# A transformer layer on one core: a third row buffer for weight units, ScalarE's queue for their transfers, down tiles copied to their place, weight pieces spread

### What does this kernel compute?

```python
h = weight[x] + 2.0 * (lora_A[x] @ lora_B)                    # (2, 1024, 512)
q, k, v = split(layernorm(h) @ W_qkv.T)
att = softmax(causal(q @ k.T / sqrt(32)))
h = h + (att @ v) @ W_out.T
# feed-forward: rows of x and of W are scaled to +-448 and rounded to fp8
def qlinear(qx, sx, sc, W, idx):
    Wr = W[:, idx]
    w_scale = max(abs(Wr), axis=1) / 448.0
    return (qx * sx) @ (fp8(Wr / w_scale) * w_scale).T * sc
g = qlinear(quant(layernorm(h)), w_gate)[:, down_reorder_index]
u = qlinear(quant(layernorm(h)), w_up)[:, down_reorder_index]
h = h + qlinear(quant(silu(g) * u), w_down)
```

### What does the change do?

- `unit_rows` has three buffers in place of two; `unit_rounded` moves to a tile of its own; the separate tile `attnT` is gone, and GpSimd normalises `out_copy` in place. ScalarE's next copy into it waits for the store of the last.
- The loads of down units, the stores of gate/up units and the loads of the feed-forward weights are issued on ScalarE's queue, no longer on SyncE's, and at other slots.
- Turned down tiles are copied by ScalarE straight to `wdT`; their staging, store and reload through DRAM are gone. `wguT` and `wdT` change places in memory.
- The pieces `w` stand in slots 11, 13, 15, 17 (15 to 18 before), the unit stages in the slots below.
- The embedding part keeps six hidden tiles in place of three.

```diff
@@
-    wdT_dram = nc.dram_tensor("wdT_scratch", (I_FF, D), BF16, kind="Internal").ap()
@@
-        wdT, srow, attn_in = parts(xT[:, :, :, :].rearrange("p a k n -> p (a k n)").bitcast(F32),
-                               NI * D // 2, NF * P, LOADS * KC * P)
-        wguT, woT = parts(late, KC * I_FF, KC * D)
+        wguT, attn_in = parts(xT[:, :, :, :].rearrange("p a k n -> p (a k n)").bitcast(F32),
+                              KC * I_FF, LOADS * KC * P)
+        wdT, woT, srow = parts(late, NI * D // 2, KC * D, NF * P)
@@
-    attnT = sb("attnT", [P, 2, C])
+    unit_rounded = sb("unit_rounded", [P, 2, 2 * D], BF16)
-    EMBS, HIDS, LROWS = 4, 3, 4
+    EMBS, HIDS, LROWS = 4, 6, 4
@@
-    unit_rows = late[:, 0:2 * WIDE].rearrange("p (u n) -> p u n", n=WIDE)
+    ROWS = 3
+    unit_rows = late[:, 0:ROWS * WIDE].rearrange("p (u n) -> p u n", n=WIDE)
@@
-    W_SLOT = 15
+    W_SLOTS = [11, 13, 15, 17]
@@
-    UNIT_AT = {"g": [{"load": -14, "max": 3, "bar": 8, "round": 11, "turn": 20},
-                     {"load": 4, "max": 9, "bar": 13, "round": 17, "turn": 28},
-                     {"load": 13, "max": 18, "bar": 20, "round": 50, "turn": 58}],
-               "d": [{"load": -14, "max": 3, "bar": 9, "round": 12, "turn": 20},
-                     {"load": 4, "max": 8, "bar": 14, "round": 17, "turn": 28},
-                     {"load": 13, "max": 18, "bar": 20, "round": 50, "turn": 58}]}
+    UNIT_AT = {"g": [{"load": -20, "max": 3, "bar": 8, "round": 11, "turn": 20},
+                     {"load": -16, "max": 5, "bar": 13, "round": 16, "turn": 28},
+                     {"load": 5, "max": 15, "bar": 20, "round": 50, "turn": 57}],
+               "d": [{"load": -20, "max": 3, "bar": 8, "round": 11, "turn": 20},
+                     {"load": -16, "max": 4, "bar": 13, "round": 16, "turn": 28},
+                     {"load": 5, "max": 15, "bar": 20, "round": 50, "turn": 57}]}
@@
-                half[34].append((None, "feed", 0))
+                half[24].append((None, "feed", 0))
+                half[36].append((None, "feed", 1))
+                ORDER[i][40].append((None, "wo", 0))
@@ gpsimd
-            if k >= 2:
-                pool.wait_ge(unit_rounded_made, k - 1)
+            if k >= ROWS:
+                pool.wait_ge(unit_rounded_made, k - ROWS + 1)
@@
-            if i >= 1:
-                pool.wait_ge(attn_stored[c], i * 16)
-            pool.tensor_tensor(attnT[:, c, :], out_copy[:, :], rdenom[:, :], ALU.mult
+            pool.tensor_tensor(out_copy[:, :], out_copy[:, :], rdenom[:, :], ALU.mult
                                ).then_inc(attn_made, 1)
@@ scalar
+        def load_unit(k):
+            _, n, part = UNITS[k]
+            begin, end = PARTS[part]
+            if k >= ROWS:
+                act.wait_ge(unit_rounded_made, k - ROWS + 1)
+            act.dma_start(unit_rows[:, k % ROWS, 0:end - begin], w_down[n * P:(n + 1) * P, begin:end]
+                         ).then_inc(down_in[k % ROWS], 16)
+
+        def store_unit(k, n):
+            _, at, _ = UNITS[k]
+            freed(act, n)
+            act.dma_start(wguT_dram.rearrange("p k (y n) -> p (k y) n", y=2)[:, :, at * P:(at + 1) * P],
+                          unit_stage.rearrange("p (k c) -> p k c", c=P)).then_inc(unit_stored, 16)
...
             elif kind == "uturn":
+                kind, at, part = UNITS[c]
+                source = work[u][:, :].bitcast(BF16)[:, 0:unit_width(c)]
                 act.wait_ge(work_made, n + 1)
-                if c >= 1:
-                    act.wait_ge(unit_stored, 16 * c)
-                act.activation(unit_stage[:, 0:unit_width(c)], work[u][:, :].bitcast(BF16)[:, 0:unit_width(c)],
-                               ACT.Copy).then_inc(work_free[u], 1)
+                if kind == "gu":
+                    act.wait_ge(unit_stored, 16 * at)
+                    act.activation(unit_stage, source, ACT.Copy).then_inc(work_free[u], 1)
+                    store_unit(c, n)
+                else:
+                    begin, end = (col // P for col in PARTS[part])
+                    act.wait_ge(x1_lo, KC)
+                    act.activation(feed_weights[1][:, begin:end, at * P:(at + 1) * P],
+                                   source.rearrange("p (k c) -> p k c", c=P), ACT.Copy).then_inc(work_free[u], 1)
@@
-                act.wait_ge(attn_made, i * NC + c)
+                act.wait_ge(attn_stored[1 - c], 16 * (i + c))
             act.activation(out_copy[:, :], outT[:, :], ACT.Copy).then_inc(out_copied, 1)
```

More of the change, by code:

```diff
@@ L97, in build @@
                    x, tok_w, lora_a, lora_b, w_qkv.rearrange("(y g p) n -> y g p n", y=3, p=P), w_out,
-                   w_gate, w_up, w_down, down_idx, h_dram, attnT_dram, wguT_dram, wdT_dram, wscale_dram)
+                   w_gate, w_up, w_down, down_idx, h_dram, attnT_dram, wguT_dram, wscale_dram)
         with ExitStack() as ctx:
@@ L117, in attend @@
 def attend(nc, ctx, identf, identb, xT, late, w_rows, woT, attn_in, feed_weights, x, tok_w, lora_a, lora_b,
-           w_qkv, w_out, w_gate, w_up, w_down, down_idx, h_dram, attnT_dram, wguT_dram, wdT_dram,
-           wscale_dram):
+           w_qkv, w_out, w_gate, w_up, w_down, down_idx, h_dram, attnT_dram, wguT_dram, wscale_dram):
     sb, ps, sem = allocators(nc, ctx, "attn")
@@ L152, in attend @@
     scale_rows = sb("scale_rows", [NF, P])
-    EMBS, HIDS, LROWS = 4, 3, 4
+    unit_rounded = sb("unit_rounded", [P, 2, 2 * D], BF16)
+    EMBS, HIDS, LROWS = 4, 6, 4
     spare = probs[:, :, :, :].rearrange("p a h c -> p (a h c)")
     emb = spare[:, 0:EMBS * D].rearrange("p (u n) -> p u n", n=D)
[L158 to L162, removed]
+    hid = spare[:, EMBS * D:(EMBS + HIDS) * D].rearrange("p (u n) -> p u n", n=D)
+    xn = spare[:, (EMBS + HIDS) * D:(EMBS + HIDS + 2) * D].rearrange("p (u n) -> p u n", n=D)
+    lrow = rdenom[:, 2 * P:2 * P + LROWS * RANK].rearrange("p (u n) -> p u n", n=RANK)
+    lrowT = rdenom[0:RANK, 0:2 * P].rearrange("p (u n) -> p u n", n=P)
+    lb = out_copy[0:RANK, :]
     WIDE = 2 * D
@@ L168, in attend @@
     late = late[:, KC * S:]
-    unit_rows = late[:, 0:2 * WIDE].rearrange("p (u n) -> p u n", n=WIDE)
-    unit_grid = late[:, 2 * WIDE:3 * WIDE]
-    unit_rounded = late[:, 3 * WIDE:4 * WIDE].bitcast(BF16).rearrange("p (u n) -> p u n", n=WIDE)
+    ROWS = 3
+    unit_rows = late[:, 0:ROWS * WIDE].rearrange("p (u n) -> p u n", n=WIDE)
+    unit_grid = late[:, ROWS * WIDE:(ROWS + 1) * WIDE]
     unit_stage = w_rows[:, 3, :].bitcast(BF16)
@@ L227, in attend @@
     attn_stored = [sem(f"attn_stored{u}") for u in range(2)]
-    pair_in = [sem(f"pair_in{u}") for u in range(2)]
-    down_in = [sem(f"down_in{u}") for u in range(2)]
+    pair_in = [sem(f"pair_in{u}") for u in range(ROWS)]
+    down_in = [sem(f"down_in{u}") for u in range(ROWS)]
     unit_max_made = sem("unit_max_made")
@@ L289, in wait_unit @@
     def wait_unit(eng, k):
-        before = [j for j in range(k % 2, k + 1, 2) if UNITS[j][0] == UNITS[k][0]]
+        before = [j for j in range(k % ROWS, k + 1, ROWS) if UNITS[j][0] == UNITS[k][0]]
         if UNITS[k][0] == "gu":
-            eng.wait_ge(pair_in[k % 2], 32 * len(before))
+            eng.wait_ge(pair_in[k % ROWS], 32 * len(before))
         else:
-            eng.wait_ge(down_in[k % 2], 16 * len(before))
+            eng.wait_ge(down_in[k % ROWS], 16 * len(before))
     def scale_tiles(k):
@@ L341, in plan_half @@
             if ahead + 1 < TURNS:
-                for c in range(KC):
-                    half[W_SLOT + c].append((ahead + 1, "w", c))
+                for slot, c in zip(W_SLOTS, range(KC)):
+                    half[slot].append((ahead + 1, "w", c))
             if ahead == G - 1:
-                for c in range(KC):
-                    half[W_SLOT + c].append((None, "xh", c))
+                for slot, c in zip(W_SLOTS, range(KC)):
+                    half[slot + 1].append((None, "xh", c))
             for n in range(NSC):
@@ L352, in plan_half @@
                 half[4 + r].append((None, "o", r))
-            half[12].append((None, "feed", 1))
+            half[12].append((None, "hid", 0))
         if 0 <= i < len(UNITS_OF):
@@ L474, in load_w @@
             sp.dma_start(w_rows[:, 0:3, :], w_qkv[:, i % G, :, :].rearrange("y p n -> p y n")).then_inc(w_in, 16)
-        def load_unit(k):
-            _, n, part = UNITS[k]
-            begin, end = PARTS[part]
-            if k >= 2:
[L480 to L515, removed]
         def load_hidden():
@@ L532, in prepare @@
                              ).then_inc(h_stored[c % HIDS], 16)
[L533 to L536, removed]
             elif kind == "z":
@@ L540, in prepare @@
                              ).then_inc(wscale_stored, 16)
-            elif kind == "feed":
-                (load_feed, load_hidden)[c]()
+            elif kind == "hid":
+                load_hidden()
             elif kind == "m" and c == 1:
@@ L554, in store @@
```

(64 more changed lines are left out.)

### What does the profiler show before the change?

One profiled execution on the slowest core, in us unless ns is written; L12 is line 12 of the kernel. 1 busy time (PEld: TensorE's weight loads), 2 busy tenths in 40 slices (PEclk: granted clock), 3 DMA queues, 4 the chain that ended last, 5 costly groups with the idle time before them and its releaser, 6 DMA issues. The chain is left out here.

```text
span 959.4 us, 11849 instructions
## 1 busy us (share of the span) xinstructions
PE 789.9 (82%) x4230; PEld 460.1 (48%) x4245; DVE 652.4 (68%) x987; ACT 441.9 (46%) x623; POOL 465.8 (49%) x356
## 2 busy tenths in 40 slices
PE   5979998997997799799799799896828788898864
PEld 1535665464564456456456446543413444455431
DVE  6643847847757775685584674474725999999993
ACT  1212126535527523733643543533605777766752
POOL 6653023855765374394294284382102355565542
PEclk9976587997998799799699799897959999999996
DMA  5482135136136016315313313445202122210000
GB/s 158 133 202 84 34 81 129 27 96 165 23 79 174 24 40 146 85 36 127 105 35 85 85 33 79 98 173 188 66 12 76 34 67 67 66 45 12 23 26 30
DMA packets 59138, 77.91 MB, mean 81 GB/s; under 512 B 26526, under 2 KB 36920, under 8 KB 58952
## 3 DMA queue, kind: packets, MB, share of 16 engines
q1 hardware_dynamic: 52455, 58.67, 21.5%
q0 software_dynamic: 6624, 18.49, 7.6%
HBM read 34.78 MB, written 16.92 MB: 54 GB/s over the span
## 5 line engine op out<-in xcount | busy, mean ns | idle before, releaser
L395 POOL TENSOR_TENSOR attn_probs<-attn_probs 128x2048 f32<-128x2048 f32 (+3 forms) x70 | 228.9, 3270 | 136.0 <-ACT attn_probs L930 95.1
L1060 DVE TENSOR_REDUCE attn_part_max<-attn_work 128x1 f32<-128x512 f32 (+3 forms) x384 | 191.9, 546 | 51.8 <-PE attn_work L745 35.6
L930 ACT ACTIVATE attn_probs<-attn_scoresT 128x1024 f32<-128x1024 f32 (+1 forms) x192 | 152.1, 810 | 129.7 <-PE attn_scoresT L829 90.5
L745 PE MATMUL attn_work<-attn_k_stack,attn_q_stack 96*128 96x512 f32 (+3 forms) x384 | 151.4, 456 | 28.3 <-DVE attn_w L1035 15.9
L720 PE MATMUL attn_work<-xT,attn_w 128*128 128x512 f32 x576 | 149.1, 409 | 8.3 <-DVE attn_qk L1030 8.3
L826 PE MATMUL attn_scoresT<-attn_q_stack,attn_k_stack 98*128 98x512 f32 (+3 forms) x384 | 135.1, 427 | 10.0 <-DMA attn_q_stack<-attn_max_rows 7.4
L720 PEld LDWEIGHTS attn_work<-xT,attn_w 128*128 128x128 f32 x576 | 108.3, 194 | 40.0 <-DVE attn_qk L1030 10.3
L745 PEld LDWEIGHTS attn_work<-attn_k_stack,attn_q_stack 96*128 96x128 f32 x384 | 80.4, 219 | 94.0 <-issue 35.3
L1430 PE MATMUL feed_gu<-late,feed_xT 128*128 128x352 bf16 x512 | 83.5, 317 | 25.2 <-DVE feed_gu_sb L1332 25.2
L826 PEld LDWEIGHTS attn_scoresT<-attn_q_stack,attn_k_stack 98*128 98x128 f32 x384 | 77.1, 213 | 26.9 <-DMA attn_q_stack<-attn_max_rows 13.8
L783 PE MATMUL attn_outT<-attn_probs,attn_v 128*32 128x512 f32 (+3 forms) x768 | 86.4, 531 | 1.8 <-ACT attn_probs L930 1.1
(11 more groups left out here) (119 smaller groups left out, 1203.6 us busy)
## 6 DMA issues: line engine op xcount, KB each, us to landing
attn_q_stack<-attn_qk SPq DMA_DIRECT2D x96, 128.0 KB, 2.7
attn_k_stack<-attn_qk POOLq DMA_DIRECT2D x64, 128.0 KB, 4.7
w_rows<-in_L_attn_W_qkv_dram SPq DMA_DIRECT2D x8, 768.0 KB, 4.7
h_scratch<-attn_probs SPq DMA_DIRECT2D x16, 256.0 KB, 2.0
attn_k_stack<-attn_qk SPq DMA_DIRECT2D x32, 128.0 KB, 4.0
attnT_scratch<-attn_attnT SPq DMA_DIRECT2D x16, 256.0 KB, 2.4
xT<-attnT_scratch SPq DMA_DIRECT2D x16, 256.0 KB, 2.9
out_dram<-feed_y SPq DMA_DIRECT2D x16, 256.0 KB, 2.0
```

Of the source, the lines that this page charges most:

```text
L395: eng.tensor_tensor(sums_at(s), sums_at(s), probs[:, PROBS_SLOT[s], :, 0:nq], ALU.add).then_inc(probs_added, 1)
L745: mm = pe.matmul(bank[:, 0:nk], q_stack[u][0:3 * HD, h, t * P:(t + 1) * P], k_stack[u][0:3 * HD, h, k0:k0 + nk], start=True, stop=not diag ...
L930: act.activation(probs[:, PROBS_SLOT[s], hp * 2:hp * 2 + 2, 0:nq], scoresT[hp][:, :, 0:nq], ACT.Exp, scale=SM_SCALE).then_inc(probs_made, 1)
L1060: dve.tensor_reduce(part_max[:, k0 // C, h, t:t + 1], work[u][:, 0:nk], AX_X, ALU.max, negate=True).then_inc(work_free[u], 1)
```

### How fast was the old version?

| | |
|---|---|
| time, median of 3 runs | 964.43 us (963.62 to 966.39) |
| the profiled execution | 961.19 us, its span 959.4 us |
| TensorE (PE) busy | 789.9 us, 82% of the span |
| VectorE (DVE) busy | 652.4 us, 68% |
| ScalarE (ACT) busy | 441.9 us, 46% |
| GpSimd (POOL) busy | 465.8 us, 49% |
| mean granted TensorE clock | 0.892 |
| first matmul of the feed-forward part | at 715.13 us |

### What was predicted before the run?

TensorE was taken to bound the attention part, where the whole change acts. Waits removed 29 us, plus clock regained 7, less ScalarE's charge 9, gave 27 us less: 937 us, range 920 to 956.

### Did it help?

Run time went down by 1.5%.

The kernel took 949.5 us (median of 4 runs, 948.45 to 950.74) beside 964.02 us before: a ratio of 0.9849, 95% interval 0.9821 to 0.9878, or 14.5 us less. The profiled execution's span is 946.6 us, mean granted clock 0.905 (0.892 before).

A forecast was written before the change was run, and what follows sets the result against it.

The forecast's parts named there:

- the hole in TensorE's work in each half: Attention part: TensorE idles mainly in one hole per half, busy 5.03 and 3.88 us of 10, granted clock falling to 0.50.
- three quarters of 38.2 us of TensorE's waits: Middle of the kernel: waits for turned units' staging 14.1, v copy 8.2, weight pieces' subtraction 15.9 us; 29 us should go.
- the detailed stall of one early half: TensorE's weight piece transpose waits 3.42 us for ScalarE's copy of v; ScalarE had idled 2.08 us for VectorE's rounding.
- the third buffer and the earlier loads, and the direct copy of the down tiles: Loads go out a half ahead, sparing VectorE and ScalarE landing waits; the copy removes eight stores and one reload.
- the spread pieces: Weight pieces spread out leave time for copy and subtraction between transposes; part of the 29 us, no size of its own.
- half of the clock's price: Five holes with some 13 us at half speed cost about 15 us; half of it, 7 us, should come back.
- ScalarE pays for issuing and waiting: ScalarE issues some 30 transfers and waits for staging and attention output stores; 9 us charged, including other ends of waits.
- all gain comes from the halves, none from the last stretch: The whole change was taken to act in the attention part; the feed-forward part keeps its length.

### Why was the prediction right in the outcome and wrong in its largest term?

The forecast was 937 us (920 to 956) from 964.4 us; 949.5 us was measured, 14.5 us less than the 964.02 us of before and about half of the 27 us forecast. That it lies in the range is in part luck: most of the gain came through waits of VectorE that the sum did not use. A half is one turn of the attention part, for one batch and four heads; in the last four turns with prepared weights two pieces of down weights each are loaded, their row maximum taken, scaled, rounded and turned.

**The main cause.** It is the move of the eight down loads off SyncE's queue. The kernel before with nothing but these loads moved to ScalarE's queue (two buffers, the old slots, the staging and its stores kept) took 948.25 us beside 961.06 us, a ratio of 0.9875 (0.9851 to 0.9898); the whole change has 0.9849 (0.9821 to 0.9878). The other parts, all together, are not told apart from nothing by these intervals. On SyncE's queue the second load of each pair stood behind twelve query stack transfers whose issue alone takes 8.15 us. VectorE then waited 7.29 us for the landing in the half with the last down units and 1.69 to 2.05 us in the three ahead; ScalarE waited for VectorE and TensorE for ScalarE. With the loads moved alone the last of these halves is 6.3 us shorter, and here the landing is the cause.

In the three halves ahead, 6.9 us shorter together, the landings are only a part. There the moved load also makes ScalarE wait for VectorE's rounding of an earlier unit, which frees the buffer, so that GpSimd's sum of the probabilities starts later and no longer lies beside that rounding: it took 4.41 us in each of these halves before and 1.22 us with the loads moved. With all unit steps of the new kernel back in their old slots VectorE waited for no landing at all, the rounding took 4.41 us, and these halves were only 1.1 us shorter than before. In the whole change the rounding took 1.22, 1.23 and 4.41 us, and the third half gained as much as the others (2.3 us), so that it isn't the rounding alone either. How the 6.9 us divide is open. The queue as such is not the cure: with the loads issued 20 of a half's 48 slots earlier, going back to SyncE's queue for them and for the unit stores left the kernel at 945.87 us, 0.9803 (0.9748 to 0.9859). In the half with the last down units, what counts is that the load isn't issued behind the stack transfers.

The Trainium skill, page "DMA: Bandwidth & Descriptors", section "Issuing engines are not separate DMA queues", says that issuing on several engines only saves the sequencer's time to initiate a transfer, usually small next to the transfer. In the half with the last down units the trace agrees that such time was what was saved, but here it is not small: 8.15 us of issue stood ahead of a load that landed 3 us after its own issue.

**That the hole in TensorE's work in each half sets the time of the attention part: right in part.** The time up to the feed-forward part fell as TensorE's idle time (by 7.9 us) and its busy time (by 5.0 us) did. But 3.2 us of the idle time went in the last stretch, at another wait, and the idle time of the first three halves did not fall.

**That three quarters of 38.2 us of TensorE's waits would go, 29 us: wrong, the term that failed.** TensorE's idle time fell by 7.9 us, where this term less the 9 us charged against it makes 20 us. The waits for the staging copy, the copy of v and the subtraction of the weight pieces were 38.2 us before and 37.1 us after. The work of VectorE and ScalarE in that part of the half stands in one order through which TensorE must pass. The wait at the transpose of a weight piece is gone in the first three halves with down units (4.5 to 4.9 us), and the transpose of v, now one slot behind that piece, waits 4.0 to 4.9 us for ScalarE there. The forecast read the detailed stall of one early half (3.42 us, gate and up units alone) and took it for all. That half did not get shorter (76.04 us before, 76.64 us after); the first three together are 1.1 us longer. The halves that gained are those in which VectorE waited for a down load, 12.9 us of VectorE's waits that the forecast did not use.

**That the third buffer and the earlier loads, and the direct copy of the down tiles, are what brings it: not borne out.** The kernel with the down loads moved alone has none of them and gained 12.8 us. With all unit steps back in their old slots and the third buffer kept, the kernel after took 952.34 us, 0.9885 (0.9861 to 0.9910), most of the gain kept. What the buffer and the copy bring by themselves was not run. One price of the new slots can be seen: GpSimd's gather of the third unit moved from slot 13 to slot 5 and waits there for VectorE's rounding, ahead of the sum of the probabilities. ScalarE's waits for that sum rose from 5.6 to 22.6 us. The rows, waits of ScalarE from 80 us on, before and then after:

```profile
ACT attn_probs L930 <- POOL attn_probs L395: 5.6, 2, 2.8
```

```profile
ACT attn_probs L939 <- POOL attn_probs L395: 22.6, 6, 5.4
```

With all unit steps back in their old slots it was 9.3 us. It does not explain that the first three halves are 1.1 us longer: with the old slots they took 229.70 us, after 229.66 us, before 228.54 us. With the new slots, but the unit stores and down loads back on SyncE's queue, they took 228.54 us as well, which points to ScalarE's issue of the stores. These are single executions, so it stays open.

**That the spread pieces bring a part: small at most.** With the pieces back in neighbouring slots the kernel took 953.57 us, 0.9897 (0.9854 to 0.9940), whose interval overlaps that of the whole change.

**That half of the clock's price comes back, 7 us: near in size.** The same matmuls took 5.0 us less; the mean granted clock of the four halves with down units rose by 0.02.

**That ScalarE pays for issuing and waiting, 9 us with other ends of waits: right as a danger, kept small by the slots.** With the unit stores and down loads back on SyncE's queue the time was 945.87 us, 3.6 us less than after by the medians, and not told apart from it. With all feed-forward loads in one slot of ScalarE's queue, one issue held ScalarE for 6.66 us and the kernel took 957.90 us, 0.9932 (0.9911 to 0.9954), 8.0 us more than with them in two slots. A wait of ScalarE's copies for the attention output's store was feared and hardly shows: 0.29 us before the copy at 665.60 us.

**That all gain comes from the halves, none from the last stretch: a term left out.** The last stretch is 3.7 us shorter, since the row maxima are sent 1.3 us after they are made and not 3.7 us, and TensorE's wait for them falls from 6.2 to 2.3 us: the loads of the feed-forward weights no longer stand ahead of them on SyncE's queue. Moving those loads did not do it in every case: with the last of them in slot 46 of ScalarE's queue the wait was 5.1 us.

### What carries over to other kernels?

Read the waits of the engine that is not the bottleneck for landings, and then the queue of the issuing engine just ahead of that transfer: a load that is asked for in time by the program can go out 8 us late behind other issues. Moving those loads to another queue gave 12.8 us here, where the whole change gave 14.5 us. Look then at what else the move shifts: a load takes its semaphore wait along to the new engine, and here this moved the work of two other engines as well. On a compute engine's queue keep large loads apart, since their issue holds the engine; and don't add up the waits of the bottleneck as if each could be removed alone, when one in-order chain feeds them all.

### What did the runs show of the hardware that was not expected?

- The issue of one transfer on ScalarE's queue took 0.33 us with little outstanding and 6.66 us behind five large ones; on SyncE's queue 8.54 us for the first load of scales, behind three large loads. In the 6.66 us ScalarE ran nothing else.
- The same four loads of the attention output took 2.37, 2.59, 5.83 and 7.52 us to issue in four kernels, and the kernels with 2.37 and 7.52 us have them in the same slot behind the same load. The four times of the kernel with 7.52 us in its profile spread over 10.9 us (939.55 to 950.40); whether this issue time varies between executions of one kernel is not shown, as each has one profile.
- With less idle time of TensorE in the hole of the half with the last down units, the granted clock came back sooner. In windows of 6 us from 598, 604 and 610 us of the kernel with the down loads moved alone TensorE is busy 5.62, 5.14 and 5.98 us at a clock of 1.00, 0.75 and 0.96; in the windows at the same place of the kernel before (606, 612 and 618 us) it is busy 2.89, 5.06 and 5.48 us at 1.00, 0.72 and 0.59.
- VectorE's rounding of a 1024 wide unit took 1.22 or 1.23 us in seven of eleven cases before. In the three that began 0.25 us behind the start of a sum on GpSimd (3.56 us) it took 4.40 to 4.41 us, and 1.22 us in the same three halves once the sum came later.
